# A last stage whose bias rows are added by TensorE, its gating product on GpSimd, and the recurrence's output kept as batch, channel, time

### What is the reference?

```python
# recurrence, per batch row and head (16 heads of 16 channels), over 256 steps
a = a_t[:, :, None, None]; b = b_t[:, :, None, None]
Sk = einsum('bhde,bhe->bhd', S, k_t)
S = a * S + b * einsum('bhd,bhe->bhde', v_t - a_t[:, :, None] * Sk, k_t)
o_t = einsum('bhde,bhe->bhd', S, q_t)
...
# last stage
g = (outs - mu) * rsqrt(var + 1e-5)              # per batch row and head
h = h + (out_gate * (g * gn_scale + gn_bias)) @ Wo + bo
x = layernorm(h)
x_int = clip(round(x / scale), -127, 127)
h = h + (x_int * scale) @ (ternary_weight - 1).T + bias
```

### Which lines change?

In the last stage, both bias rows are split into three bf16 parts each before the first turn (the second row divided by the activation scale first), and TensorE adds them to its sums with one more matmul for each of the 8 outputs of a turn, of a matrix of ones with the parts. GpSimd's two additions of bias rows go, and the gating product moves from VectorE to GpSimd. VectorE takes the output first in a turn. In memory the recurrence's output is now batch, channel, time: SyncE stores a tile in 8 transfers rather than one, and loads it in 2 per turn rather than 4. The diff, cut to its core:

```diff
@@ the recurrence: its output to memory @@
-                    sp.sem_inc(o_stored[slot], 16)
+                    sp.sem_inc(o_stored[slot], 16 * G)
...
                     sp.wait_ge(o_ready, done(tb * PAIRS + PAIRS - 1))
-                    dst = d["o"][bass.ds(tb, 1)].rearrange("a (g b) (h e) t -> (b h) (a g) (e t)", g=G, h=NH)
-                    sp.dma_start(dst, o[:, slot].rearrange("p g e t -> p g (e t)")).then_inc(o_stored[slot], 16)
+                    sp.sem_inc(s_gate, 1)
+                    for g in range(G):
+                        dst = d["o"][g * (B // G):(g + 1) * (B // G), :, bass.ds(tb * TB, TB)].rearrange("b (h e) t -> (b h) e t", h=NH)
+                        sp.dma_start(dst, o[:, slot, g]).then_inc(o_stored[slot], 16)
...
-        "o": (T // TB, B, D, TB),
+        "o": (B, D, T),
@@ the last stage: loads @@
                     for hf in range(H2):
-                        for bb in range(2):
-                            src = d["o"][:, bass.ds(i * 2 + bb, 1), hf * P:(hf + 1) * P, :].rearrange("k a p t -> p (k a) t")
-                            sp.dma_start(o[:, slot, hf, bb].rearrange("p (k t) -> p k t", t=TB), src).then_inc(in_loaded[slot], 16)
+                        src = d["o"][bass.ds(i * 2, 2), hf * P:(hf + 1) * P, :].rearrange("b p t -> p b t")
+                        sp.dma_start(o[:, slot, hf], src).then_inc(in_loaded[slot], 16)
@@ the last stage: GpSimd @@
-                def bias_hidden(i, slot):
+                def gate_outputs(i, slot):
+
                     inputs(pool, i, slot)
-                    nc.gpsimd.tensor_tensor(hid[:, slot], hid[:, slot], row(0), ALU.add).then_inc(hid_biased, 1)
+                    pool.wait_ge(o_normed, done(i))
+                    pool.wait_ge(projected, done(i - FLY))
+                    nc.gpsimd.tensor_tensor(y[:, slot], o_n[:, slot], gate[:, slot], ALU.mult).then_inc(gated, 1)
...
-                def bias_h2(i, slot):
-
-                    pool.wait_ge(h2_ready, done(i))
-                    pool.wait_ge(out_ready, done(i - FLY))
-                    nc.gpsimd.tensor_tensor(h2[:, slot], h2r[:, slot], row(1), ALU.add).then_inc(h2_biased, 1)
-
-                turns(pool, [(scales, 2), (bias_h2, 2), (bias_hidden, 0)], NP, FLY)
+                turns(pool, [(gate_outputs, 1), (scales, 2)], NP, FLY)
@@ the last stage: VectorE @@
+                nc.vector.tensor_copy(row_whole[:, 0], rows[:, 0])
+                step(nc.vector.tensor_scalar(row_whole[:, 1], rows[:, 1], qs[:, 2:3], None, ALU.mult))
+                for k in range(3):
+                    step(nc.vector.tensor_copy(row_part[:], row_whole[:]))
+                    if k < 2:
+                        step(nc.vector.tensor_copy(row_left[:], row_part[:]))
+                        step(nc.vector.tensor_tensor(row_whole[:], row_whole[:], row_left[:], ALU.subtract))
+                    if k == 0:
+                        step(nc.vector.tensor_scalar(row_parts[:], row_part[:], ident[:, 0:1], None, ALU.mult))
+                    else:
+                        step(nc.vector.scalar_tensor_tensor(out=row_parts[:], in0=row_part[:], scalar=ident[:, k:k + 1],
+                                                            in1=row_parts[:], op0=ALU.mult, op1=ALU.add))
...
-                    nc.vector.tensor_tensor(y[:, slot], o_n[:, slot], gate[:, slot], ALU.mult).then_inc(gated, 1)
...
-                                                              scalar=qs[:, 1:2], in1=h2[:, slot, js], op0=ALU.mult, op1=ALU.add)
+                                                              scalar=qs[:, 1:2], in1=h2r[:, slot, js], op0=ALU.mult, op1=ALU.add)
...
-                turns(dve, [(gate_outputs, 1), (residual, 2), (quantise, 3), (output, 6)], NP, FLY)
+                turns(dve, [(output, 6), (residual, 2), (quantise, 3)], NP, FLY)
@@ the last stage: TensorE (project, then multiply) @@
                     for j in range(NT):
+                        to = p_o[slot % 2 * 2 + j // 2][:, (j % 2) * D:(j % 2 + 1) * D]
+                        nc.tensor.matmul(to, ones[:], row_parts[:, 0], start=True, stop=False)
                         for hf in range(H2):
-                            last = nc.tensor.matmul(p_o[slot % 2 * 2 + j // 2][:, (j % 2) * D:(j % 2 + 1) * D],
-                                                    y[:, slot, hf, j * P:(j + 1) * P], wo[:, hf], start=(hf == 0), stop=(hf == H2 - 1))
+                            last = nc.tensor.matmul(to, y[:, slot, hf, j * P:(j + 1) * P], wo[:, hf], start=False, stop=(hf == H2 - 1))
...
                     for j in range(NT):
+                        to = p_f[j // 2][:, (j % 2) * D:(j % 2 + 1) * D]
+                        nc.tensor.matmul(to, ones[:], row_parts[:, 1], start=True, stop=False)
                         for k in range(3):
                             for hf in range(H2):
-                                last = nc.tensor.matmul(p_f[j // 2][:, (j % 2) * D:(j % 2 + 1) * D], xqt[:, slot, hf, j * P:(j + 1) * P],
-                                                        parts[:, k, hf], start=(k + hf == 0), stop=(k == 2 and hf == H2 - 1))
+                                last = nc.tensor.matmul(to, xqt[:, slot, hf, j * P:(j + 1) * P],
+                                                        parts[:, k, hf], start=False, stop=(k == 2 and hf == H2 - 1))
```

More of the change, by code:

```diff
@@ L1035, in delta_scan @@
         o_stored = s.sems("o_stored")
+        s_gate = s.sem("s_gate")
         a_gate, v_gate, e_gate, p_gate = s.sem("a_gate"), s.sem("v_gate"), s.sem("e_gate"), s.sem("p_gate")
@@ L1135, in _ @@
                 for slot in range(SLOTS):
-                    sp.wait_ge(o_stored[slot], stored_to(NTB // SLOTS))
+                    sp.wait_ge(o_stored[slot], G * stored_to(NTB // SLOTS))
             @block.gpsimd
@@ L1372, in segment @@
                                         dve.wait_ge(inv_kept, done(tb * G + G - 1))
-                                        dve.wait_ge(o_stored[slot], (tb - slot) * (16 // SLOTS) + 16)
+                                        dve.wait_ge(o_stored[slot], (tb - slot) * (16 * G // SLOTS) + 16 * G)
                                         if not isinstance(tb, int) or tb > 1:
@@ L1503, in finish @@
         qs = s.sb("qs", [P, 4])
+        ones = s.sb("ones", [P, P], BF16)
+        row_left = s.sb("row_left", [P, 2, D])
+        row_part = s.sb("row_part", [P, 2, D], BF16)
+        row_whole = s.sb("row_whole", [P, 2, D])
+        row_parts = s.sb("row_parts", [P, 2, D], BF16)
         half = s.sb("half", [P, NT])
@@ L1510, in finish @@
         h2r = s.sb("h2r", [P, FLY, NT, D])
-        h2 = s.sb("h2", [P, FLY, NT, D])
         xs = s.sb("xs", [P, FLY, NT, D])
@@ L1528, in finish @@
         in_loaded = s.sems("in_loaded", FLY)
-        hid_biased, h2_biased = s.sem("hid_biased"), s.sem("h2_biased")
         o_normed, gated, projected, h2_ready = s.sem("o_normed"), s.sem("gated"), s.sem("projected"), s.sem("h2_ready")
@@ L1534, in finish @@
         out_stored = s.sems("out_stored", FLY)
+        ones_set = s.sem("ones_set")
         v_gate, p_gate, a_gate, t_gate = s.sem("v_gate"), s.sem("p_gate"), s.sem("a_gate"), s.sem("t_gate")
@@ L1572, in _ @@
                     sp.wait_ge(out_stored[slot], stored_to(NP // FLY))
-            IN = 16 * (2 * H2 + 2)
+            IN = 16 * (H2 + 2)
             def inputs(eng, i, slot):
                 eng.wait_ge(in_loaded[slot], (i - slot) * (IN // FLY) + IN)
-            def row(n):
-                return rows[:, n:n + 1, :].broadcast_to([P, NT, D])
             @block.gpsimd
             def _(pool):
-                for sm in (hid_biased, h2_biased, shift_ready):
+                for sm in (gated, shift_ready):
                     pool.sem_inc(sm, HEAD_START)
+                nc.gpsimd.memset(ones[:], 1.0).then_inc(ones_set, 1)
                 pool.wait_ge(loaded, 16 * n_loads)
@@ L1605, in scales @@
                     nc.gpsimd.tensor_tensor(shift, nmean, rq, ALU.mult).then_inc(shift_ready, 1)
-                def bias_h2(i, slot):
-                    pool.wait_ge(h2_ready, done(i))
-                    pool.wait_ge(out_ready, done(i - FLY))
-                    nc.gpsimd.tensor_tensor(h2[:, slot], h2r[:, slot], row(1), ALU.add).then_inc(h2_biased, 1)
-                turns(pool, [(scales, 2), (bias_h2, 2), (bias_hidden, 0)], NP, FLY)
+                turns(pool, [(gate_outputs, 1), (scales, 2)], NP, FLY)
             @block.vector
             def _(dve):
-                for sm in (gated, h2_ready, stats_done, mv_ready, xq_ready, out_ready):
+                for sm in (h2_ready, stats_done, mv_ready, xq_ready, out_ready):
                     dve.sem_inc(sm, HEAD_START)
@@ L1638, in _ @@
                 dve.sem_inc(parts_ready, 1)
[L1640 to L1644, removed]
-                    nc.vector.tensor_tensor(y[:, slot], o_n[:, slot], gate[:, slot], ALU.mult).then_inc(gated, 1)
                 def residual(i, slot):
                     dve.wait_ge(projected, done(i))
```

(6 more changed lines are left out.)

### Where does the old version spend its time?

How to read it: one execution, slowest core, us unless ns; L and a number is a source line. 1 busy time by engine, 2 the same in 40 slices (tenths; PEclk the granted TensorE clock), 3 DMA queues, 4 the chain that set the end, 5 groups by cost and what they waited for, 6 DMA issues and landing times. The chain is left out here.

```text
span 4248.2 us, 63726 instructions
## 1 busy us (share of the span) xinstructions
PE 3685.6 (87%) x15535; PEld 2366.5 (56%) x15535; DVE 3469.0 (82%) x4595; ACT 2180.2 (51%) x4361; POOL 2299.4 (54%) x2730
## 2 busy tenths in 40 slices
PE   8976999999999999439999999999999999995776
PEld 7874555555555565225555555555555555563665
DVE  5554676767777677579999999999999999994998
ACT  2102777777777777524444444444444444443554
POOL 5512323233333332057777777777777777763886
PEclk9997999999999999779999999999999999997899
DMA  3320233333333333500010101001010010002885
GB/s 107 121 93 20 61 76 75 76 75 76 75 76 75 76 72 74 141 23 22 22 50 22 50 22 42 30 15 50 30 43 22 22 50 22 20 0 57 216 225 163
DMA packets 643638, 274.84 MB, mean 65 GB/s; under 512 B 549217, under 2 KB 573426, under 8 KB 643570
## 3 DMA queue, kind: packets, MB, share of 16 engines
q1 hardware_dynamic: 630770, 253.17, 23.3%
q10 hardware_dynamic: 8704, 16.78, 1.3%
q0 software_dynamic: 4096, 4.20, 0.5%
HBM read 137.75 MB, written 136.32 MB: 65 GB/s over the span
## 5 line engine op out<-in xcount | busy, mean ns | idle before, releaser
L1265 ACT ACTIVATE scan_S<-scan_S,scan_alpha 128x256 f32<-128x256 f32 x2048 | 790.2, 448 | 1040.5 <-DVE scan_Sq L1336 778.9
L1439 PE MATMUL scan_S<-scan_uk,scan_ident 128*128 128x512 f32 x2048 | 1021.3, 616 | 211.4 <-ACT scan_S L1265 136.2
L1189 POOL TENSOR_TENSOR scan_uk<-scan_u,scan_qk 128x512 f32<-128x512 f32 x1024 | 1106.4, 1102 | 84.0 <-POOL scan_u L1179 79.0
L1451 PE MATMUL scan_p_o<-scan_Sq,scan_ident 128*128 128x256 f32 x4096 | 969.3, 380 | 2.9 <-DVE scan_Sq L1336 2.9
L1451 PEld LDWEIGHTS scan_p_o<-scan_Sq,scan_ident 128*128 128x128 f32 x4096 | 780.1, 190 | 327.2 <-issue 247.0
L1439 PEld LDWEIGHTS scan_S<-scan_uk,scan_ident 128*128 128x128 f32 x2048 | 344.2, 189 | 633.8 <-POOL scan_uk L1189 536.0
L1330 DVE TENSOR_REDUCE scan_r<-scan_Sk 128x64 f32<-128x1024 f32 x512 | 626.9, 1224 | 19.9 <-issue 2.3
L1326 DVE TENSOR_TENSOR scan_Sk<-scan_S,scan_qk 128x1024 f32<-128x1024 f32 x512 | 626.1, 1223 | 20.6 <-PE scan_S L1439 17.3
L1336 DVE TENSOR_TENSOR scan_Sq<-scan_S,scan_qk 128x1024 f32<-128x1024 f32 x512 | 620.9, 1213 | 0.0
L924 PE MATMUL lay_p_y<-lay_w,lay_hid 128*128 128x256 f32 x2048 | 457.2, 381 | 33.0 <-ACT lay_hid L829 33.0
L924 PEld LDWEIGHTS lay_p_y<-lay_w,lay_hid 128*128 128x128 f32 x2048 | 384.1, 190 | 98.3 <-issue 45.9
(11 more groups left out here) (197 smaller groups left out, 4826.9 us busy)
## 6 DMA issues: line engine op xcount, KB each, us to landing
scratch_qkv<-lay_conv_out SPq DMA_DIRECT2D x384, 128.0 KB, 3.4
scan_qk<-scratch_qkv SPq DMA_DIRECT2D x128, 256.0 KB, 2.8
scratch_residual<-emb_x SPq DMA_DIRECT2D x64, 256.0 KB, 2.0
lay_res<-scratch_residual ACTq DMA_DIRECT2D x32, 512.0 KB, 3.9
scratch_hidden<-lay_h SPq DMA_DIRECT2D x32, 512.0 KB, 3.6
scratch_gate<-lay_gate SPq DMA_DIRECT2D x32, 512.0 KB, 4.2
scan_v<-scratch_qkv SPq DMA_DIRECT2D x64, 256.0 KB, 3.5
scratch_o<-scan_o SPq DMA_DIRECT2D x8, 2048.0 KB, 7.9
```

The source lines that it names most:

```text
L1189: nc.gpsimd.tensor_tensor(uk[x][:, gs], us, over_d(1, slot, at, t), ALU.mult).then_inc(uk_ready[x], 1)
L1265: last = nc.scalar.activation(S[x][:, g], S[x][:, g], ACT.Copy, scale=alpha[:, x * GC + g, bass.ds(n, 1)])
L1439: last = nc.tensor.matmul(S[x][:, bank * 2:bank * 2 + 2].rearrange("p g e d -> p (g e d)"), ident[:], uk[x][:, bank * 2:bank * 2 + 2].rear ...
L1451: last = nc.tensor.matmul(p_o[slot][:, 0:2 * G * DH], ident[:], Sq[:, slot, e].rearrange("p t g d -> p (t g d)"), start=(e == 0), stop=(e ...
```

### How fast was the old version?

| | |
|---|---|
| median of 3 runs | 4250.06 us (4248.64 to 4250.84) |
| the profiled execution's own time | 4250.05 us |
| its span | 4248.2 us |
| TensorE busy | 3685.6 us, 87% |
| VectorE busy | 3469.0 us, 82% |
| GpSimd busy | 2299.4 us, 54% |
| ScalarE busy | 2180.2 us, 51% |
| first instruction of the last stage (chain of waits) | at 3910.09 us |
| residual sums of the last stage, 22 turns apart (chain of waits) | at 3986.03 and 4191.14 us |
| 24 bf16 matmuls of one turn at the very end (chain of waits) | 2.79 us |
| a store of the recurrence's output, issue to landing | 7.9 us for 2048 KB |

### What did the forecast say?

VectorE was taken to bound the last stage before the change, TensorE after it at 8.2 us a turn. 4250 - 34 (last stage) + 30 (recurrence) gave about 4245 us, no clear change; range 4218 to 4288.

### What happened to the run time?

Change in run time: +0.64%.

| | before | after |
|---|---|---|
| median (lowest to highest) | 4249.85 us (4248.64 to 4250.84) | 4276.47 us (4274.23 to 4280.49) |
| ratio to before, 95% interval | | 1.0064 (1.0046 to 1.0081) |
| profiled execution's own time, its span | 4250.05, 4248.2 us | 4277.04, 4275.2 us |
| first instruction of the last stage at | 3910.09 us | 3927.55 us |
| the last stage, from there to the end | 338.1 us | 347.7 us |

The kernel became slower by 26.6 us. By the two traces, 17.5 us of it arise before the last stage and 9.6 us in it, although VectorE is busy for 65 us less in all (3403.9 us against 3469.0).

The account below looks back on a forecast made before the run.

Parts of the forecast that it names:

- The sign of the last stage: Last stage: forecast to get faster, its turn falling from 9.32 to 8.2 us, 34 us won over 31 turns.
- the first term: Last stage: 31 turns, each 1.1 us shorter, 34 us won.
- the second: Recurrence: the slower store delays the next group's loads, 5 us in each of six tiles, 30 us lost.
- TensorE then takes over: Last stage: with VectorE down to 7.5 us, TensorE bounds the turn at 8.4 us or less, taken as 8.2.
- VectorE's relief: Last stage: without the gating product (1.22 us) and with quicker rounding, VectorE falls to 7.5 us a turn.
- the guess on the rounding: Last stage: contention with GpSimd slows VectorE's rounding (1885 ns against 419 for clipping); fewer GpSimd operations may quicken it.
- The loss in the recurrence: Recurrence: loads queue behind the store; some 3 us of slack, then 5 us stop each of six tiles, 30 us.
- The rate: Recurrence's store: 128-byte pieces move at about 150 GB/s, so 2.1 MB takes 14 us instead of 6.5.
- The start of the last stage: Before the last stage's first turn: splitting the rows costs some 5 us, which lighter first loads give back.
- The way to slower that was named: Recurrence: 128-byte writes at half rate, each tile stalling 14 us more, time near 4300 us; slower overall had chance 0.36.

### Why was the prediction wrong?

The prediction set 34 us won in the last stage against 30 us lost in the recurrence and came to 4245 us, no clear change, where 4276.47 us was measured. The sign of the last stage was wrong: it lost 9.6 us, and the parts ahead of it lost 17.5 us. That the measured time still lies in the stated range of 4218 to 4288 us is no merit of the sum: the first term was off by 44 us and the second by 12 us the other way.

- **The main cause.** In the last stage the gating product, on GpSimd, was put behind the scales of an earlier item. That closed a loop of waits over two turns: output, residual sum and statistics on VectorE, scales and product on GpSimd, then a whole turn of TensorE. A turn took 9.53 us, against 9.32 before, and the stage 347.7 us against 338.1. With the same work, but the product taken one turn earlier and ScalarE's normalising put first in its turn, a turn took 7.40 us and the kernel 4213.81 us, 0.9913 of the kernel before. With the product back on VectorE and all else as changed, a turn took 8.39 us and the kernel 4241.81 us. So the order around GpSimd's product lost those 62.7 us, not the added work. Opening the two-turn loop alone was not enough: with only the product taken one turn earlier the kernel took 4268.99 us at 9.22 us a turn, because a loop of one turn through ScalarE's normalising took its place and VectorE was held up beside the product.
- **The clock's part in it.** Of 12 rounds of the two-turn loop in the changed kernel (4002.12 to 4230.80 us), seven have a stretch at half of TensorE's full clock behind its gap, and take 19.4 to 19.8 us; the five without it take 18.0 to 18.5 us, about 9.1 us a turn. By that estimate the loop alone kept nearly all of the gain away, and the low clock took the turn past the 9.32 us of before.
- **The step that failed** is "TensorE then takes over", with 8.2 us a turn. It took the next busiest engine for the bound once VectorE was relieved. TensorE's own turn was even shorter than that, 7.40 us once nothing held it, but it stood waiting for the product, 66.6 us in the stage (18.1 of them once, at its start). The prediction summed each engine's work and did not follow the loop from one turn to the next, though the diff shows its links: the lags of the stages, the product ahead of the scales in GpSimd's list, the output first in VectorE's. Whether taking the output last again would have opened the loop too was not run.
- **VectorE's relief was real.** VectorE's busy share in the last stage fell from 48 to 35 of 50 us, which is 6.7 us a turn where 7.5 was forecast (a figure that its rows don't add up to: 9.0 us busy less 1.2 us of product is 7.8, and the guess on the rounding was given no size). It became idle time. The guess that GpSimd had held up the rounding is borne out: it fell from 1885 to 670 ns, and in the kernel before it began while GpSimd added a bias row, and ended 0.55 us after it (the two lines below are from GpSimd's and VectorE's timelines of that kernel). The same pattern is seen when the product was taken one turn earlier alone: VectorE's last product of the quantising, which has two inputs and takes 0.69 us elsewhere, took 2.71 us beside GpSimd's product and ended 0.55 us after it. The Trainium skill, "SBUF — State Buffer", section "Who interferes with whom", says that a VectorE instruction with two inputs in SBUF and a GpSimd instruction that reads SBUF exclude each other: the one that issues second waits for the whole of the first. The trace agrees for this product, with GpSimd's 2.37 us first and VectorE's 2.71 us lasting past its end.
```profile
4100.08 2.36 POOL L1592 TENSOR_TENSOR fin_hid<-fin_hid,fin_rows 128x1024 f32<-128x1024 f32 x1
...
4101.02 1.97 DVE L1676 TENSOR_SCALAR fin_rounded<-fin_xs 128x1024 bf16<-128x1024 f32 x1
```
- **The loss in the recurrence** was right in kind and too large: 30 us were predicted, and some 17 to 18 came (the next stage begins 17.5 us later; with the old order in memory put back the kernel took 4258.57 us, 17.9 us less). The waiting itself was sized well: ScalarE's waits for loads rose from 20.4 to 48.9 us, 4.8 us in each of six tiles where 5 were forecast. But VectorE, which is busy 9.9 of 10 us there, had work left meanwhile and stood only some 3 us a tile (0.87 and 2.61 us in one of them); the prediction took ScalarE's whole wait for the recurrence's loss. The rate was off too: the 128-byte pieces move at about 174 GB/s, not 150, so that a store of 2.1 MB takes 12 us, not 14. That the loads' place behind the store was the whole price is shown: with the next group's loads sent ahead of an unchanged store, the kernel took 4261.34 us, the squares' waits for loads fell from 48.9 to 20.0 us, and the next stage began within 1.4 us of the kernel before.
- **The start of the last stage** was predicted to come out even, 5 us of splitting the bias rows against lighter first loads, and did not: the first residual sum comes 7.2 us later after the stage's start. In the trace VectorE splits the rows from 3942.16 to 3948.4 us, ahead of the factors that ScalarE's first normalising waits for. The lighter first loads saved little there: with the old order in memory and its heavier loads the first residual sum came 33.8 us after the start, against 32.8. The cost of the splits was read in the trace only; no run isolates it.
- **The way to slower that was named**, 128-byte writes at half the assumed rate and a time near 4300 us, is not what happened either: the writes ran faster than assumed.

### What carries over to other kernels?

Before moving an operation to a less busy engine, write down for each engine its order within a turn and follow the waits round until they meet the same operation again: the length of such a loop, divided by the turns that it spans, bounds the turn as surely as the busiest engine does. Here it showed as every engine idle by turns, and as a chain of waits that ran through VectorE, GpSimd and TensorE and back. The slower store was harmless here once nothing needed soon stood behind it; look at what is issued behind a store on the same queue, and whether that can go first.

### What did the runs show of the hardware?

- TensorE's granted clock can fall behind a gap, but did not behind each. In the changed kernel it stood idle for 3.07 us until the product came at 4212.49 us, ran on, and then had 0.52 of full speed, about its lower level of 1.2 GHz, from 4213.70 to 4217.20 us and 1.00 behind. After a gap of 3.06 us that ended at 4003.53 us it kept 1.00, the upper level. With the gaps removed, by the product and the normalising taken earlier, it was at 1.00 from 4000 to 4150 us; so it was there with the product back on VectorE, where TensorE had a gap of 0.7 to 1.2 us in each turn. What decides whether it falls is not shown. A low stretch was worth about 1.5 us in a round of two turns.
```profile
4213.70:4217.20 3.50, 3.50 (x11) 2.44 (x10) 2.77 (x9) 0.50 (x2) 2.34 (x4) 0.52 1.00 317
4217.20:4221.70 4.50, 4.50 (x44) 3.98 (x43) 0.00 (x0) 2.97 (x6) 2.55 (x2) 1.00 0.32 121
```
- A transfer of 2,048 pieces of 128 bytes held SyncE for 1.4 us (eight in 11.31 us), where one of 2 MB in 2 KB runs held it for 0.41 us. So the loads behind the eight left 10.9 us later than before. At the 174 GB/s that the pieces moved at, 256 KB take 1.5 us, nearly the time that each held SyncE, so the trace does not tell whether the issuing or the moving of the pieces sets it.
- GpSimd's product did not hold VectorE up everywhere. When it was taken early, with the normalising first, it ran beside VectorE's output and residual sum, which each read a result of TensorE and one other tile, and the mean times of VectorE's operations stayed as in the changed kernel (rounding 680 ns against 670, last product of the quantising 692 against 693, output 746 in both).
